# A Perceiver layer that computes its scores a second time, transposed, instead of transposing its probabilities

### Which function is being tuned?

```python
h = jnp.concatenate([x, latents], axis=1)
q = (latents @ q_w + q_b).reshape(b, k_len, NH, DH)
kv = (h @ kv_w + kv_b).reshape(b, p + k_len, NH, DH, 2)
kmat, v = (kv[..., 0], kv[..., 1])
attn = jnp.einsum('bkhd,bnhd->bhkn', q, kmat) / DH
full_mask = jnp.concatenate([attention_mask.astype(bool), jnp.ones((b, k_len), bool)], axis=-1)
attn = jnp.where(full_mask[:, None, None, :], attn, -jnp.inf)
attn = jax.nn.softmax(attn.astype(jnp.float32), axis=-1).astype(q.dtype)
attn_out = jnp.einsum('bhkn,bnhd->bkhd', attn, v).reshape(b, k_len, H)
attn_out = attn_out @ out_w + out_b + residual
out = rmsnorm(attn_out, postnorm_w)
out = jax.nn.gelu(out @ mlp_w1 + mlp_b1) @ mlp_w2 + mlp_b2
return out + residual
```

### What was edited?

The probabilities are no longer transposed. The scores are computed twice. `s` now gives the maxima only: two matmuls per head over a stack of 97 rows, whose last row holds the mask (against ones). After four heads one transpose (`m`) turns the eight columns of maxima into rows; ACT and DVE split them, and two DMAs put them as two more rows (negative maxima, hi and lo) under the queries. `e` computes the scores transposed, keys on the partitions: four matmuls of 256 columns per head over 99 rows. ACT takes the exponentials of them in two halves of 128x512 with no bias and no sum, and copies hi in the same halves (POOL does that copy for every fourth head); POOL subtracts to get lo. `c` reads these parts directly. Ones beside the values make `c` produce the sums of the probabilities too, and the division comes after it: DVE takes a reciprocal over 32x256 of PSUM per head, and multiplies the context by it once per four heads. The maxima buffer and the exponentials' buffer are one each (`S[0]`, `S[1]`). The DMAs that stack rows move from POOL's queue to SP's, whose loads of weights are written out in order for layer 1; the final RMS norm works in place in `res`. The core of the diff:

```diff
-    for u in range(UNITS):
-        for h in range(G1):
-            nu, nh = u + (h + 2) // G1, (h + 2) % G1
-            if nu < UNITS:
-                plan.append(("s", nu, nh))
-            plan += [("t", u, 2 * h), ("t", u, 2 * h + 1)]
-            if u or h:
-                plan.append(("c", u, h - 1) if h else ("c", u - 1, G1 - 1))
...
+    for g in range(groups):
+        u, i = divmod(g, 2)
+        h, last = 4 * i, g == groups - 1
+        plan += [("e", u, h)]
+        if g:
+            plan += [("c", u, 3) if i else ("c", u - 1, 7)]
+        if u and not i:
+            plan += [("y", u, 0), ("y", u, 1), ("x", u - 1, 1)]
...
+        plan += [("e", u, h + 1)]
+        if u < UNITS - 1:
+            plan += [("v", u + 1, i)]
+        plan += score(g + 1, 0) + [("c", u, h)]
+        plan += [("e", u, h + 2)] + score(g + 1, 1) + [("c", u, h + 1)] + score(g + 1, 2)
+        if u:
+            plan += [("o", u - 1, i)]
+        if i:
+            plan += [("x", u, 0)]
+        plan += [("e", u, h + 3)] + score(g + 1, 3) + follow(g + 2, "q") + follow(g + 1, "m") + follow(g + 2, "k")
+        plan += [("c", u, h + 2)]
...
@@ SP @@
+                    if kind == "m":
+                        sp.wait_ge(ring_free, s.job((kind, u, i)) + 5)
+                        alone(sp)
+                        for z in range(2):
+                            at = MASK_AT + 1 + z
+                            sp.dma_start(f32(lq[i][at:at + 1, :, :]).rearrange("p f (q n) -> p (f q) n", n=P),
+                                         f32(mrow[:, z, :])).then_inc(rows_done, 16)
@@ POOL, l1 @@
+                    if kind == "e":
+                        at = head % 2
+                        for z in range(2):
+                            part = slice(2 * z, 2 * z + 2)
+                            if i % 4 == 3:
+                                pool.wait_ge(e_done, 2 * head + z + 1)
+                                g.tensor_scalar(lpt[0][:, at, part, :], p1[:, at, part, :], 1.0, 1.0, ALU.mult,
+                                                ALU.mult).then_inc(ph_pool, 1)
+                            pool.wait_ge(*p_hi_done(head, z))
+                            g.tensor_tensor(lpt[1][:, at, part, :], p1[:, at, part, :], f32(lpt[0][:, at, part, :]),
+                                            ALU.subtract).then_inc(pl_done, 1)
@@ ACT, l1 @@
-                    if kind == "t":
-                        hd, half = divmod(i, 2)
-                        if half == 0 and (u, hd) != (UNITS - 1, G1 - 1):
-                            exps_of(u * G1 + hd + 1)
-                        hi_of(s, None, e, lpt[0][:, hd % 2, half, :])
+                    if kind == "e":
+                        at = head % 2
+                        act.wait_ge(st_full, head + 1)
+                        if head >= 2:
+                            act.wait_ge(pl_done, 2 * (head - 1))
+                        for z in range(2):
+                            a_.activation(p1[:, at, 2 * z:2 * z + 2, :], S[1][:, z, :].rearrange("p (b n) -> p b n", n=SEQ),
+                                          ACT.Exp, scale=SCALE1).then_inc(e_done, 1)
+                        for z in range(2):
+                            if i % 4 < 3:
+                                act.wait_ge(e_done, 2 * head + z + 1)
+                                a_.activation(lpt[0][:, at, 2 * z:2 * z + 2, :], p1[:, at, 2 * z:2 * z + 2, :],
+                                              ACT.Copy).then_inc(ph_act, 1)
@@ DVE, l1 @@
-                    if kind == "t":
-                        hd, half = divmod(i, 2)
-                        if half == 0 and (u, hd) != (UNITS - 1, G1 - 1):
-                            recip_of(u * G1 + hd + 1)
-                        lo_of(s, None, e, lpt[0][:, hd % 2, half, :], lpt[1][:, hd % 2, half, :])
                     if kind == "s":
-                        head = u * G1 + i
-                        nmax(s.score(head), head % 4, head % 2, KEYS1, SCALE1)
-                        if head == 1:
-                            recip_of(0)
+                        dve.wait_ge(top_full, head + 1)
+                        v_.tensor_reduce(nml[:, i // 4, i % 4, :], S[0][:, :, :], AX.X, ALU.max).then_inc(top_done, 1)
+                    if kind == "x":
+                        dve.wait_ge(ring_free, s.job(("c", u, 4 * i + 3)) + 5)
+                        v_.tensor_tensor(csum[:, i, :], csum[:, i, :], rcp[:, i, :], ALU.mult).then_inc(sum_done, 1)
                     if kind == "c":
                         if i % 4 == 0:
                             dve.wait_ge(cl_done, s.h * 2 * UNITS + 2 * u + i // 4 - 2 + 3)
+                        r, top, sums = 32 * (i % 4), 32 * (i % 2), 64 - 64 * (i % 2)
+                        dve.wait_ge(ring_full, s.job(e) + 1)
+                        v_.reciprocal(rcp[r:r + 32, i // 4, :], bank[sums:sums + 32, 0:SEQ])
                         dve.wait_ge(hi_done, s.job(e) + 1)
-                        r = 32 * (i % 4)
-                        v_.tensor_tensor(csum[r:r + 32, i // 4, :], bank[0:32, 0:SEQ], cpart[:, i % 2, :],
+                        v_.tensor_tensor(csum[r:r + 32, i // 4, :], bank[top:top + 32, 0:SEQ], cpart[0:32, i % 2, :],
                                          ALU.add).then_inc(ring_free, 1)
@@ PE, l1 @@
-                        pe.wait_ge(exp_done, s.score(head) + 1)
+                        pe.wait_ge(top_done, head)
                         for q in range(2):
-                            dst = S[head % 2][:, q, :]
-                            t_.matmul(dst, lq[STACK, i // 4, i % 4, q * P:(q + 1) * P], lk[STACK, i // 4, i % 4, :],
-                                      start=True, stop=False)
-                            ins = t_.matmul(dst[:, 0:SEQ], ones[MASK_AT:MASK_AT + 1, :], maskrow[:, b * SEQ:(b + 1) * SEQ],
-                                            start=False, stop=True)
-                        ins.then_inc(s_full, 1)
-                    if kind == "t":
-                        hd, half = divmod(i, 2)
-                        if half == 0:
-                            pe.wait_ge(p_done, s.score(u * G1 + hd) + 1)
-                        transposes(s, None, e, [p1[:, hd % 2, q, kt * P:(kt + 1) * P]
-                                                for kt in (2 * half, 2 * half + 1) for q in range(2)])
+                            ins = t_.matmul(S[0][:, q, :], lq[g][STACK, i % 4, q * P:(q + 1) * P], lk[g][STACK, i % 4, :],
+                                            start=True, stop=True)
+                        ins.then_inc(top_full, 1)
+                    if kind == "e":
+                        g = i // 4
+                        if i % 4 == 0:
+                            pe.wait_ge(rows_done, 32 * (head // 4 + 1))
+                        pe.wait_ge(e_done, 2 * head)
+                        for kt in range(4):
+                            ins = t_.matmul(S[1][:, kt // 2, (kt % 2) * SEQ:(kt % 2 + 1) * SEQ],
+                                            lk[g][STACK_T, i % 4, kt * P:(kt + 1) * P], lq[g][STACK_T, i % 4, :],
+                                            start=True, stop=True)
+                        ins.then_inc(st_full, 1)
                     if kind == "c":
...
-                            for c in range(2):
-                                ins = t_.matmul(bank[:, 0:SEQ], lv[:, kt, i * 64:i * 64 + P],
-                                                lpt[c][:, i % 2, kt // 2, (kt % 2) * SEQ:(kt % 2 + 1) * SEQ],
-                                                start=(z == 0), stop=(z == 7))
-                                z += 1
+                        for z in range(2):
+                            for kt in range(4):
+                                if kt % 2 == 0:
+                                    pe.wait_ge(*((pl_done, 2 * head + kt // 2 + 1) if z else p_hi_done(head, kt // 2)))
+                                ins = t_.matmul(bank[0:96, 0:SEQ], lvt[:, kt, at:at + 96], lpt[z][:, head % 2, kt, :],
+                                                start=(z + kt == 0), stop=(z + kt == 4))
```

More of the change, by code:

```diff
@@ L95, in l1_plan @@
     u = UNITS - 1
-    return plan + [("c", u, G1 - 1)] + each("L", 0) + [("x", u, 1), ("o", u, 0), ("o", u, 1)]
+    return plan + [("c", u, 7), ("x", u, 1), ("o", u, 0), ("o", u, 1)]
+TAIL = each("L", 0)
 L1_PLAN = l1_plan()
-L1_JOBS = [e for e in L1_PLAN if e[0] not in "sx"]
+L1_JOBS = [e for e in L1_PLAN if e[0] not in "seyx"]
 L1_QK = [e for e in L1_PLAN if e[0] in "qk"]
@@ L155, in outputs_after @@
         n = 0
-        while at + n < len(self.order) and self.order[at + n][0] in "OGo":
+        while at + n < len(self.order) and self.order[at + n][0] in "OGov":
             n += 1
@@ L208, in schedule @@
         xs = segs[-1][1][0]
-        put(1, Seg("l1", L1_JOBS, h, n0 + SET_L1, phase=3, scores=UNITS * G1, src=xs))
+        put(1, Seg("l1", L1_JOBS, h, n0 + SET_L1, phase=3, src=xs))
         n = n0 + SET_MLP2
@@ L243, in build @@
         gel = sb("gel", [P, 2, 512])
```

(141 more changed lines are left out.)

184 lines of the change are left out of this document (100 added, 84 removed).

### What does the profiler show before the change?

How to read it: one execution, slowest core, us unless ns; L and a number is a source line. 1 busy time by engine, 2 the same in 40 slices (tenths; PEclk the granted TensorE clock), 3 DMA queues, 4 the chain that set the end, 5 groups by cost and what they waited for, 6 DMA issues and landing times.

```text
span 3542.1 us, 56011 instructions
## 1 busy us (share of the span) xinstructions
PE 3417.3 (96%) x19904; PEld 2934.4 (83%) x19904; DVE 2056.3 (58%) x3568; ACT 1708.3 (48%) x3681; POOL 1365.9 (39%) x1454
## 2 busy tenths in 40 slices
PE   7999999999999999989999999999999999999899
PEld 6888888888878778777878888888888787877777
DVE  5555566555562478874265555665555625788732
ACT  3444444444443477763344444444444335777632
POOL 5333344434342344353153434344343423444421
PEclk9999999999999999999999999999999999999999
DMA  3111111101011211112220101111111112011111
GB/s 106 50 39 42 35 45 37 48 27 54 27 44 58 69 28 40 24 33 83 77 76 28 53 27 46 34 37 48 33 48 33 42 55 78 18 40 25 43 60 39
DMA packets 65823, 161.59 MB, mean 46 GB/s; under 512 B 21456, under 2 KB 21456, under 8 KB 64656
## 3 DMA queue, kind: packets, MB, share of 16 engines
q1 hardware_dynamic: 59136, 135.77, 12.0%
q0 software_dynamic: 6544, 23.91, 2.6%
HBM read 138.68 MB, written 8.39 MB: 42 GB/s over the span
## 4 chain that ended last, share of the span: by engine, by line
PE 82%; DVE 10%; ACT 3%; POOL 3%; issue 2%; ACTq 0%; DVEq 0%; POOLq 0%
PE ring L1318 68%; PE ring L1338 6%; PE scores L1318 4%; PE ring L1590 3%; DVE arena L1242 3%; DVE nms L953 2%; DVE nm L951 2%; PE scores L1571 1%; PE scores L1573 1%; POOL hT_lo L473 1%; ACT probs L684 1%; POOL probs L489 1%; DVE res L947 1%; POOL arena L473 1%; DVE arena L918 1%
## 5 line engine op out<-in xcount | busy, mean ns | idle before, releaser
L1318 PE MATMUL ring<-w_hi,arena 128*128 128x512 f32 x2176 | 738.7, 399 | 29.1 <-POOL arena L613 13.6
L456 POOL TENSOR_TENSOR w_lo<-w_raw,w_hi 128x1024 fp32r<-128x1024 f32 (+1 forms) x224 | 507.6, 2269 | 357.2 <-ACT w_hi L662 357.2
L489 POOL TENSOR_SCALAR probs<-probs,rc 128x256 f32<-128x256 f32 (+1 forms) x768 | 413.3, 554 | 402.6 <-DVE rc L957 402.1
L473 POOL TENSOR_TENSOR arena<-tmp,arena 128x512 fp32r<-128x512 f32 x160 | 210.7, 1317 | 892.2 <-ACT arena L679 892.2
L684 ACT ACTIVATE probs<-scores,nms 128x257 f32<-128x257 f32 (+1 forms) x768 | 412.2, 542 | 257.2 <-DVE nms L953 252.0
L1318 PEld LDWEIGHTS ring<-w_hi,arena 128*128 128x128 f32 x2176 | 413.1, 190 | 119.5 <-issue 16.6
L1318 PE MATMUL ring<-hT_hi,w_hi 128*128 128x512 f32 (+1 forms) x1280 | 474.2, 370 | 7.2 <-POOL hT_lo L473 3.4
L1318 PE MATMUL ring<-hT_lo,w_hi 128*128 128x512 f32 (+1 forms) x1280 | 471.7, 369 | 0.0
L1318 PE MATMUL ring<-hT_hi,w_lo 128*128 128x512 f32 (+1 forms) x1280 | 471.5, 368 | 0.0
L1318 PE MATMUL ring<-w_lo,arena 128*128 128x512 f32 x1088 | 430.7, 396 | 0.0
L947 DVE TENSOR_TENSOR res<-ring,res 128x512 f32<-128x512 f32 x416 | 285.2, 686 | 232.2 <-PE ring L1318 225.7
(11 more groups left out here) (95 smaller groups left out, 6543.0 us busy)
## 6 DMA issues: line engine op xcount, KB each, us to landing
w_raw<-wsets SPq DMA_DIRECT2D x208, 512.0 KB, 3.5
vr_raw<-vrows SPq DMA_DIRECT2D x52, 256.0 KB, 3.7
arena<-arena POOLq DMA_DIRECT2D x32, 256.0 KB, 3.1
res<-x SPq DMA_DIRECT2D x16, 256.0 KB, 3.7
latents<-res POOLq DMA_DIRECT2D x4, 1024.0 KB, 4.8
arena<-arena POOLq DMA_DIRECT2D x32, 128.0 KB, 2.2
res<-latents POOLq DMA_DIRECT2D x4, 1024.0 KB, 6.7
out<-res SPq DMA_DIRECT2D x16, 256.0 KB, 2.0
```

Of the source, the lines that this page charges most:

```text
L456: ins = g.tensor_tensor(W[1][:, lo:lo + width], w_raw[:, lo:lo + width], f32(W[0][:, lo:lo + width]), ALU.subtract)
L473: g.tensor_tensor(dst_lo, src, f32(dst_hi), ALU.subtract).then_inc(tmp_done, 1)
L489: ins = g.tensor_scalar(dst[:, q, :], dst[:, q, :], rc[:, j, q:q + 1], 1.0, ALU.mult, ALU.mult)
L1318: ins = t_.matmul(dst, lhs[a], rhs[b], start=(k == 0), stop=(k == n - 1))
```

### How long did it take before?

| what | value |
|---|---|
| device time, median of 3 runs | 3545.01 us (3543.01 to 3550.2) |
| profiled execution: time / span in the trace | 3543.95 / 3542.1 us |
| granted TensorE clock, mean | 0.987 |
| PE busy | 3417.3 us (96%) |
| PE weight loads (PEld) busy | 2934.4 us (83%) |
| DVE busy | 2056.3 us (58%) |
| ACT busy | 1708.3 us (48%) |
| POOL busy | 1365.9 us (39%) |

### What happened to the run time?

Run time went up by 1.9%.

The changed kernel took 3615.34 us (median of 4 runs, 3608.63 to 3615.81) against 3545.68 us of the kernel before on the same chip: a ratio of 1.0191, with a 95% interval of 1.0173 to 1.0208. It is slower by about 70 us.

A forecast was written before the change was run, and what follows sets the result against it. TensorE was taken to bound the attention units, busy 44.1 of 46 us; its work would fall to about 34.5 and units to 39 us, so 16 x 7 = 112 us gained, about 3435 us, range 3385 to 3560.

The forecast's parts named there:

- a reciprocal over 32x256: On VectorE, eight added per unit: assumed to cost what the add of the same 32x256 costs, 0.41 us.
- the work per unit of VectorE, GpSimd and ScalarE: In the attention units after the change: VectorE near 30 us, GpSimd 28 to 30, ScalarE near 33.
- The strongest way to the slower side: On VectorE: reciprocal takes 2 us, VectorE needs 43 to 44 per unit, units reach 47, about 3565 us; no separate chance.
- all slower outcomes together: Whole kernel: chance 0.20 of being slower, against 0.74 faster and 0.06 within 0.2%.
- a unit of 39 us: In the two attention halves: three engines at 30 to 34 us, coupled in order, give 39 us instead of 46.
- the largest (34.5 us): TensorE's work per unit, falling from 44 to about 34.5 us without mask matmuls and transposes.
- It does not bind by itself: Chain from transposed scores to context: about 5 us for two heads in flight, so not binding by itself.
- sixteen equal units: Attention in the two halves: 16 units, each gaining 7 us, 112 us in all.
- all TensorE work at full clock: TensorE in the attention units: busy 44.1 of 46 us at full clock before; a head falls from 3.25 to about 2.05.
- the forecast of 0.5 for these and 1.0 for the context: TensorE per head: two score matmuls of 512 columns about 0.5 us, the context staying at about 1.0.

### Why was the prediction wrong?

The prediction was 3435 us (3385 to 3560), with a gain of 112 us; the kernel takes 3615 us. The miss is 180 us.

**The main cause is the reciprocal on VectorE.** The prediction reckoned a reciprocal over 32x256 at what the add of the same shape costs, 0.41 us; it takes 1.75 us, 128 times. This is the term of the sum that failed and turned the sign. With nothing changed but these reciprocals made into copies of the same shape (418 ns), which leaves out the division, the kernel took 3542.8 us instead of 3615.3: 72.6 us, as much as the whole slowdown against 3545.5 us. With the division kept, but one reciprocal of 128x256 per four heads, it took 3572.4 us, 60% of that gain for two thirds of the VectorE work taken out; that is still 27 us above the kernel before. The path is direct: the maxima have a single PSUM buffer, VectorE reads it behind a reciprocal and an add, and TensorE waited for it for 17.1 us in 200, against 3.5 us with copies.

**Right: the work per unit of VectorE, GpSimd and ScalarE, but for this term.** VectorE was forecast near 30 us, and 43 to 44 if a reciprocal took 2 us; it has 41.1, which is 30.4 without the 8 x 1.34 us that the reciprocal costs over a copy. GpSimd was forecast at 28 to 30 us and has 30.8, ScalarE 33 and has 31.1. The strongest way to the slower side was named with its mechanism, a slow reciprocal, and its unit of 47 us was near the measured 47.8. But it had 3565 us for it, which was 50 us short, mostly for the ends of each stage, told below. And all slower outcomes together got a chance of 0.20, though the only rows of a reciprocal in the kernel before were over two columns and said nothing of its cost per column (1300 to 1500 us):

```profile
L957 DVE RECIPROCAL rc<-rsum 128x2 f32<-128x2 f32 x36 | 5.7, 159 | 0.5
```

The estimate of 0.4 us was a guess by likeness to another operation.

The Trainium skill, "VectorE: DVE Perf Modes", section "Walkthrough: the 8-slice pipeline in each mode", says that reciprocal is an iterative divide with a repeat count of 8. The trace agrees with the direction: (1751 - 159) / 254 = 6.3 ns per column between the reciprocals over 2 and over 256 columns, where the reduction of 1024 columns takes 1.2 ns each (1216 / 1024). That is about five times as much per column; no run shows how the repeat count leads to this figure.

**Wrong: that engines with 30 to 34 us of work each give a unit of 39 us.** Without the reciprocals' cost the unit is 43 to 44 us where 39 were forecast, and the kernel 108 us above the forecast. The prediction added up each engine's work, took the largest (34.5 us) and allowed 4.5 us for their being coupled in order. It needed about 9. "It does not bind by itself" was said of the chain from transposed scores over exponential, copy and subtraction to the context, and that was read without the work that the same engines put between its links. ScalarE spends 1.95 + 2.80 us in one burst on the new q and k before it touches the next exponentials; while it does, GpSimd idles (4.2 and 5.3 us at two such bursts of the kernel with copies), TensorE runs out of heads, and afterwards the subtractions of 1.29 us come in a row. With copies in place of the reciprocals, cutting GpSimd's subtractions to a quarter of their columns gave 34 us more (3508.4 us), cutting ScalarE's parts of q and k gave 19 us (3523.6 us), and taking away the wait for the rows of maxima that come by DMA gave nothing (3546.2 us): the wait only moved from the DMA to the exponentials. None of these brings the forecast time. How much all of them would give together, and how much a plan with the projections spread between the heads would, was not run and stays open.

**Wrong: sixteen equal units.** The forecast multiplied a unit's gain by 16, but the ends of each stage go another way. The two stages grew by 29.8 and 32.7 us. Six units in the middle of each, from the first context of the second unit to that of the last, grew by only 12.4 and 11.3 us (274.9 to 287.3 us in the first half). The other 17.4 and 21.4 us lie at the ends. In the first half, from the first projection to the first context is 36.3 us, where it was 27.9: a group of four maxima, a transpose and two DMAs now come before the first exponential. The first unit's contexts take 1.6 us less than before. The last unit, from its first context to its last, takes 40.0 us instead of 24.3; no projections are left there to cover the chain, and TensorE is busy for 57% of the time. The way out to the output matmuls is 5.2 us shorter (9.6 to 4.4 us). With copies for the reciprocals a unit is 2.1 and 2.7 us shorter than before (means over six, first and second half), which gives 12.7 and 16.0 us over these units, and the ends take 12.0 and 14.6 us of it back: hence 3542.8 us and not less.

**Not seen: a wait costs TensorE twice.** The prediction took all TensorE work at full clock. In the kernel after, the granted clock was 0.93 from 1300 to 1500 us and 0.73 in the last 45 us of the stage; in the kernel before it was 1.00 from 1300 to 1580 us. TensorE's timeline of the kernel after has eight context matmuls at a granted clock of 1.00 (2.4 GHz), and eight at 0.50 (1.2 GHz), after waits of 1.51, 1.99 and 4.50 us; the clock had fallen to 0.50 by 1572 us and was still there at 1583:

```profile
1457.20 0.63 PE L1696 MATMUL scores<-arena 97*128 97x512 f32 x2
1457.67 1.10 PE L1723 MATMUL ring<-arena 128*96 128x256 f32 x8
1458.61 0.64 PE L1705 MATMUL scores<-arena 99*128 99x256 f32 x4
```
```profile
1569.81 0.74 PE L1705 MATMUL scores<-arena 99*128 99x256 f32 x4 [1.51 <-DMA arena<-mrow]
...
1573.50 1.22 PE L1705 MATMUL scores<-arena 99*128 99x256 f32 x4 [1.99 <-ACT probs L959]
...
1580.46 2.02 PE L1723 MATMUL ring<-arena 128*96 128x256 f32 x8 [4.50 <-POOL arena L716]
1582.28 1.06 PE L1705 MATMUL scores<-arena 99*128 99x256 f32 x4
```

By the distance of the starts the eight take 0.94 us at the full clock and 1.82 at half of it. At the full clock the two score matmuls take 0.47 us, so the forecast of 0.5 for these and 1.0 for the context was right. TensorE is nevertheless busy for 37.9 us per unit, where 34.5 were forecast: part of what its shorter work should have brought was paid back through the clock. How much of the time is due to the clock alone no run isolates. The Trainium skill, "TensorE: Matmul & The Clock Gate", Part 1, says that the array's clock is gated to 1.2 GHz when the engine has been idle and back to 2.4 GHz when it is busy again; the trace agrees, with 0.50 and 1.82 us after the waits above, and 1.00 and 0.94 us before them.

### What carries over to other kernels?

Price every new operation by a row of the same operation and a like number of columns; where the trace has none, the operation's cost is the main risk and belongs in the chances, not in a side sentence. Where one engine stops being the bottleneck and three others come near it, do not take the largest sum of work as the length of the period: walk the list of each in-order engine from one link of the chain to the next, with the bursts that lie between them. And a wait that looks large in the trace need not be worth anything: here the DMA wait of 14 us in 200 gave back nothing when it was taken out, because TensorE then waited as long for the exponentials.

### What did the runs show of the hardware?

- A VectorE reciprocal in float32 took 159 ns over 2 columns, 1751 ns over 32x256 from PSUM and 1747 ns over 128x256 from SBUF: about 6.3 ns per column between 2 and 256, and the same at 256 columns for 32 partitions from PSUM and 128 from SBUF. A copy of 32x256 out of PSUM took 418 ns. Stacking four heads on the partitions thus costs one reciprocal in place of four, besides a copy for each head.
- GpSimd's subtraction took 1289 ns over 128x512 and 459 ns over 128x128: a quarter of the columns, but a third of the time.
- ScalarE's biased copy on 32 partitions took 680 ns for 512 columns, 466 ns for 256 and 305 ns for 64 from PSUM, so that cutting its columns to an eighth saved little more than half of it.
